# Neighbour sums with 128 slot rows: classes spread in two halves, W turned by four DMAs, slot stage two sums from the end

### What is the reference?

```python
h = relu(layernorm(x))                       # x: 1354 x 512
q = h[sub] @ Wq.T + bq                       # pairs (sub, obj): 10000, 8 heads of 64
k = h[obj] @ Wk.T + bk
att = (q * k).sum(-1) / sqrt(64)
scores = zeros(8, n, n); scores[:, sub, obj] = att
scores = where(adj == 0, -inf, scores)       # adj: 1354 x 1354, under 2% ones
scores[:, i, i] = 1e-7
out = x + (softmax(scores, axis=2).sum(0) / 8) @ h
```

### What was edited?

- The spread is cut in two halves; the first stands in SP's queue ahead of the loads of adj tiles 3 to 10, the second behind the load of tile 6. The classes go to DRAM from ACT's queue.
- `pick` reads the test's product out of PSUM; ACT's copy is gone. One sum matmul stands between two batches instead of two.
- W is split in halves as it lies (ACT `high_w`, DVE `low_w`, 128x2048 each, two of each), and turned by four DMA transposes of 512 KB in SP's queue, ahead of the stores. PE's 32 transposes are gone.
- The ring of kept sums has six places instead of four.
- The slots are numbered in the sum of tile 9 and their rows projected in the sum of tile 10, one tile later each. Constants and the first weights come after the test on DVE; the overflow count comes earlier, and so does the read of its flag at the end.

```diff
-    AHBUF = 4
+    AHBUF = 6
...
+            sp.wait_ge(class_stored, 16)
+            spread(0)
             for t in range(ABUF, T):
                 load_a(t)
+                if t == SPREAD_TILE:
+                    spread(1)
...
+            sp.wait_ge(bits_done, 1)
+            for s, ready in enumerate((w_high, w_low)):
+                for n in range(2):
+                    sp.wait_ge(ready, n + 1)
+                    sp.dma_start(w_parts[:, n, s, :, :, :].rearrange("p o c e -> p (o c) e"), w16[:, n, s, :],
+                                 transpose=True).then_inc(w_turned[n], 16)
...
+            keep_a(TEST_TILE + 1)
+            act.wait_ge(w_in, 32)
...
+            high_w(0)
+            high_w(1)
+            keep_ah(TEST_TILE)
+            square_w(0)
+            square_w(1)
+            keep_a(TEST_TILE + 2)
+            keep_ah(TEST_TILE + 1)
+            square_w(2)
+            square_w(3)
+            keep_a(TEST_TILE + 3)
+            keep_ah(TEST_TILE + 2)
...
                     for b in range(BATCHES):
                         test(b)
-                        n = min(2 * b + 2, 2 * T)
-                        sum_neighbours(t, n, min(n + 2, 2 * T))
+                        sum_neighbours(t, b + 2, b + 3)
...
-            t = SLOT_TILE
+            t = T - 2
...
+            sum_neighbours(t, 0, 8)
             pe.wait_ge(counts_ready, 1)
             nc.tensor.matmul(p_base, before16[0:EP, :], hit_part[:], start=True, stop=True).then_inc(base_done, 1)
-            sum_neighbours(t, 12, 2 * T)
+            sum_neighbours(t, 8, 14)
             pe.wait_ge(tops_ready, 1)
             pe.wait_ge(onehot_ready, 1)
             add_slots()
+            sum_neighbours(t, 14, 2 * T)
+            t = T - 1
...
             turn_parts(0, parts_sub)
-            sum_neighbours(t, 12, 16)
+            sum_neighbours(t, 8, 10)
+            pe.wait_ge(w_turned[0], 32)
             project(p_q, 0, 0, CC, 0)
...
-            sum_neighbours(t, 0, 6)
+            sum_neighbours(t, 10, 13)
...
-                V.tensor_tensor(picked, tested[:, b % 4, :], picked, ALU.mult).then_inc(test_picked, 1)
+                V.tensor_tensor(picked, p_w[b % 2][:], picked, ALU.mult).then_inc(test_picked, 1)
...
             candidates()
+            low_w(0)
+            low_w(1)
+            constants()
+            weights(0)
             plain_rows(0)
             plain_rows(1)
-            for k in range(0, 4):
-                low_w(k)
+            plain_rows(2)
             weights(1)
-            plain_rows(2)
             plain_rows(3)
-            for k in range(4, 8):
-                low_w(k)
             plain_rows(4)
+            weights(2)
             plain_rows(5)
-            weights(2)
             plain_rows(6)
```

More of the change, by code:

```diff
@@ L63, in build @@
     TEST_TILE = 5
-    TURN_W = {6: (0, 4), 7: (4, 8)}
     COUNTS = {1: (1, 2), 2: (2, 4), 3: (4, 6), 4: (6, 8), 5: (8, T)}
-    SLOT_TILE = 8
+    SPREAD_TILE = 6
     LATE = 9
-    AHBUF = 4
-    assert SLOT_TILE + 3 == T and LATE + 2 == T
+    AHBUF = 6
+    assert LATE + 2 == T
     WHOLE = 12582912.0
@@ L153, in build @@
         late = w_space[:, 0:2 * CC * H].rearrange("p (k h) -> p k h", h=H)
-        w_parts = w_space[:, 2 * CC * H:4 * CC * H].bitcast(fp16).rearrange("p (n c s h) -> p n c s h", n=2, c=CC, s=2)
+        w_parts = w_space[:, 2 * CC * H:4 * CC * H].bitcast(fp16).rearrange("p (n s o c e) -> p n s o c e", n=2, s=2, o=CC, e=P)
         space16 = w_space[:, :].bitcast(fp16)
@@ L164, in build @@
         at += P
-        tested = space16[:, at:at + 4 * BATCH * P].rearrange("p (b e) -> p b e", b=4)
-        assert at + 4 * BATCH * P <= 8 * CC * H
+        assert at <= 8 * CC * H
         w_square = sb("w_square", [P, CC])
@@ L174, in build @@
         a16 = sb("a16", [P, T, N], fp16)
+        w16 = a16[:].rearrange("p t n -> p (t n)")[:, 0:4 * CC * H].rearrange("p (n s k) -> p n s k", n=2, s=2)
+        W16_TILES = (4 * CC * H + N - 1) // N
         a_t = sb("a_t", [P, TBUF, T, P], fp16)
@@ L225, in build @@
         h_sub, h_obj, n_row = (late[:, k, :] for k in range(3))
-        x_sub = sb("x_sub", [P, H])
-        ah_sub = sb("ah_sub", [P, H])
+        x_sub, ah_sub = late[:, 6, :], late[:, 7, :]
         hs_t = sb("hs_t", [P, 2, CC, 2, P], fp16)
@@ L234, in build @@
         count_sub = sb("count_sub", [P, 1])
-        prod = sb("prod", [P, CC, P])
+        prod = late[:, 4, :].rearrange("p (o e) -> p o e", e=P)
         mx = sb("mx", [P, HEADS])
@@ L242, in build @@
         wts = sb("wts", [P, 2])
-        y = sb("y", [P, H])
+        y = late[:, 5, :]
         zero_w = sb("zero_w", [P, 1])
@@ L290, in build @@
         class_stored = sem("class_stored")
-        class_spread = sem("class_spread")
+        class_spread = [sem(f"class_spread{n}") for n in range(2)]
         ident_ready = sem("ident_ready")
@@ L301, in build @@
         test_done = sem("test_done")
-        test_kept = sem("test_kept")
         test_picked = sem("test_picked")
@@ L313, in build @@
         h_stored = sem("h_stored")
-        w_turned = sem("w_turned")
         w_high = sem("w_high")
-        w_kept = sem("w_kept")
+        w_low = sem("w_low")
+        w_turned = [sem(f"w_turned{n}") for n in range(2)]
         w_squared = sem("w_squared")
@@ L718, in _, with spread @@
                 sp.dma_start(diag[0:LAST, FULL:T], own[FULL * P:N, :]).then_inc(diag_in, 16)
-            sp.wait_ge(class_kept, 1)
-            sp.dma_start(pair_dram[0:2 * TESTED * P, :].rearrange("(e i) o -> e (i o)", i=P),
-                         class_rows[:]).then_inc(class_stored, 16)
+            def spread(n):
+                a, b = n * TESTED, (n + 1) * TESTED
+                sp.dma_start(onehot[:, a:b, :].rearrange("p e i -> p (e i)"),
+                             pair_dram[a * P:b * P, :].rearrange("(o n) i -> o (n i)", o=1).broadcast_to(
+                                 [P, TESTED * P])).then_inc(class_spread[n], 16)
+            sp.wait_ge(class_stored, 16)
+            spread(0)
             for t in range(ABUF, T):
                 load_a(t)
[L724 to L727, removed]
+                if t == SPREAD_TILE:
+                    spread(1)
             for n, b in enumerate((bq, bk)):
@@ L752, in _ @@
                 store(u)
-                if u == SLOT_TILE - 2:
+                if u == 4:
                     sp.wait_ge(weights_ready, len(GROUPS))
@@ L812, in _, with high_w @@
         def _(act):
-            def keep_w(k):
-                act.wait_ge(w_turned, k + 1)
-                nc.scalar.activation(w_parts[:, k // CC, k % CC, 0, :], p_w[k % 2][:], ACT.Copy,
+            def high_w(n):
+                nc.scalar.activation(w16[:, n, 0, :], w_raw[:, n, :, :].rearrange("p o c -> p (o c)"), ACT.Copy,
                                      scale=W_SPLIT).then_inc(w_high, 1)
@@ L889, in powers @@
                 last.then_inc(power_ready, 1)
[L891 to L895, removed]
             act.wait_ge(class_turned, 1)
             nc.scalar.activation(class_rows[:], p_class, ACT.Copy).then_inc(class_kept, 1)
+            act.wait_ge(class_kept, 1)
+            act.dma_start(pair_dram[0:2 * TESTED * P, :].rearrange("(e i) o -> e (i o)", i=P),
+                          class_rows[:]).then_inc(class_stored, 16)
             powers()
@@ L910, in _ @@
             count_a(0)
-            for t in range(1, SLOT_TILE):
+            for t in range(1, TEST_TILE + 1):
                 keep_a(t)
-                if t == TEST_TILE:
+                if t == TEST_TILE - 1:
                     act.wait_ge(a_masked, T)
@@ L916, in _ @@
                         act.dma_start(w_raw[:, n, :, :], w.rearrange("(o p) c -> p o c", p=P)).then_inc(w_in, 16)
[L917 to L921, removed]
-                    count_a(u)
[L923 to L930, removed]
-            act.wait_ge(a_counted, T)
-            for m in range(CC):
-                square_w(m)
+                for u in range(*COUNTS[t]):
+                    count_a(u)
+                keep_ah(t - 1)
+            keep_a(TEST_TILE + 1)
+            act.wait_ge(w_in, 32)
+            act.wait_ge(any_ready, T - 1)
+            act.wait_ge(a_counted, T)
+            act.wait_ge(a_turned, W16_TILES)
+            high_w(0)
[9 more added lines that the diff above has]
+            keep_ah(TEST_TILE + 2)
+            keep_a(TEST_TILE + 4)
             nc.scalar.activation(warm[:], zero_w[:], ACT.Exp)
-            keep_ah(SLOT_TILE)
-            keep_a(SLOT_TILE + 2)
+            keep_ah(TEST_TILE + 3)
+            keep_a(TEST_TILE + 5)
             keep_hs(0)
@@ L954, in _ @@
         def _(pe):
[L955 to L964, removed]
             def turn_a(t):
@@ L1005, in test @@
                 if b >= 2:
-                    pe.wait_ge(test_kept, b - 1)
+                    pe.wait_ge(test_picked, b - 1)
                 nc.tensor.matmul(p_w[b % 2][:], packed, onehot[:, b * BATCH:(b + 1) * BATCH, :], start=True,
```

(96 more changed lines are left out.)

### Where does the old version spend its time?

One profiled execution on the slowest core, in us unless ns is written; L12 is line 12 of the kernel. 1 busy time (PEld: TensorE's weight loads), 2 busy tenths in 40 slices (PEclk: granted clock), 3 DMA queues, 4 the chain that ended last, 5 costly groups with the idle time before them and its releaser, 6 DMA issues.

```text
span 136.0 us, 1945 instructions
## 1 busy us (share of the span) xinstructions
PE 94.3 (69%) x638; PEld 52.3 (38%) x638; DVE 93.3 (69%) x279; ACT 71.6 (53%) x128; POOL 63.4 (47%) x62
## 2 busy tenths in 40 slices
PE   0000357659989999599409978879696799999500
PEld 0000323014445454355306445543262478765100
DVE  2788999999729779756692559489628961257970
ACT  4067899980499999887213254289822331002000
POOL 4677778788788888400057777500017202000300
PEclk9999999977999999999975799999779999999975
DMA  2999984898799999960008001708404362000014
GB/s 42 356 374 308 363 218 113 287 319 294 252 303 379 367 402 396 396 217 0 0 0 309 1 0 44 270 1 311 155 0 131 107 231 77 5 0 2 5 49 124
DMA packets 12253, 24.50 MB, mean 180 GB/s; under 512 B 4086, under 2 KB 4222, under 8 KB 12111
## 3 DMA queue, kind: packets, MB, share of 16 engines
q1 hardware_dynamic: 9183, 21.01, 44.3%
q10 hardware_dynamic: 1056, 2.10, 4.1%
q0 software_dynamic: 2000, 1.22, 3.7%
HBM read 16.25 MB, written 8.19 MB: 180 GB/s over the span
## 4 chain that ended last, share of the span: by engine, by line
DVE 33%; PE 31%; DMA 19%; ACT 7%; issue 6%; SPq 1%; DVEq 1%; ACTq 0%
PE p_ah L985 15%; DMA w_space<-pair_dram 10%; DMA a_space<-in_adj_dram 5%; ACT ht L842 4%; DMA xt<-in_x_dram 4%; PE p_s L1052 4%; DVE o_t L1393 3%; DVE a L1344 3%; PE p_w L962 3%; DVE w_space L1247 2%; DVE o_t L1397 2%; PE p_w L1007 2%; DVE stats L1305 2%; DVE h_parts L1337 2%; PE p_w L1164 1%
## 5 line engine op out<-in xcount | busy, mean ns | idle before, releaser
L985 PE MATMUL p_ah<-h_parts,a_t 128*128 128x512 f16 (+3 forms) x242 | 64.6, 411 | 5.3 <-ACT a_t L858 4.5
L772 POOL DMA_INDIRECT adj_at<-in_adj_dram,pair_at_i x35 | 41.9, 1197 | 12.0 <-issue 10.4
L985 PEld LDWEIGHTS p_ah<-h_parts,a_t 128*128 128x128 f16 (+3 forms) x242 | 24.2, 105 | 33.0 <-issue 6.7
L772 POOL DMA_INDIRECT adj_cand<-in_adj_dram,cand_at_i x14 | 14.0, 1001 | 17.1 <-DVE cand_at_i L1282 13.2
L972 PE MATMUL p_tr<-ident,a 128*128 128x128 f16 (+3 forms) x121 | 8.9, 225 | 11.5 <-DVE a L1344 9.2
L867 ACT ACTIVATE hs_t<-a 128x1354 f16<-128x1354 f16 (+1 forms) x11 | 14.6, 1330 | 0.5
L876 ACT ACTIVATE ah<-p_ah 128x512 f32<-128x512 f32 x9 | 5.3, 591 | 17.7 <-PE p_ah L985 8.2
L856 ACT ACTIVATE a_t<-p_tr 128x1280 f16<-128x1280 f16 (+1 forms) x11 | 13.1, 1188 | 1.9 <-PE p_tr L972 1.9
L972 PEld LDWEIGHTS p_tr<-ident,a 128*128 128x128 f16 (+3 forms) x121 | 7.8, 103 | 14.5 <-DVE a L1344 9.6
L1344 DVE TENSOR_SCALAR a<-a_space 128x1354 f16<-128x1354 f32 (+1 forms) x11 | 9.6, 880 | 3.5 <-DMA a_space<-in_adj_dram 3.3
L1349 DVE SCALAR_TENSOR_TENSOR w_space<-p_w,w_space 128x512 f16<-128x512 f32 x8 | 5.3, 688 | 8.1 <-ACT w_space L816 8.1
(11 more groups left out here) (207 smaller groups left out, 134.0 us busy)
## 6 DMA issues: line engine op xcount, KB each, us to landing
a_space<-in_adj_dram SPq DMA_DIRECT2D x10, 677.0 KB, 6.6
w_space<-pair_dram SPq DMA_DIRECT2D x1, 2816.0 KB, 13.2
out_dram<-o_t SPq DMA_DIRECT2D x10, 256.0 KB, 2.4
ah_dram<-ah SPq DMA_DIRECT2D x9, 256.0 KB, 2.8
xt<-in_x_dram SPq DMA_DIRECT2D x2, 1024.0 KB, 6.9
h_dram<-h_parts SPq DMA_DIRECT2D x2, 1024.0 KB
a_space<-in_L_gnn_Wq_dram ACTq DMA_DIRECT2D x1, 1024.0 KB, 8.7
a_space<-in_L_gnn_Wk_dram ACTq DMA_DIRECT2D x1, 1024.0 KB, 11.0
```

Of the source, the lines that this page charges most:

```text
L772: return pool.indirect_dma_start(dst, None, flat(adj), bass.IndirectOffsetOnAxis(ap=at, axis=0))
L985: last = nc.tensor.matmul(p_ah[t % 2][0:r, :], a_t[0:rows(j), t % TBUF, j, 0:r], half[0:rows(j), j, :], start=(n == 0), stop=(n == 2 * T - 1))
```

### How fast was the old version?

| what | us |
|---|---|
| median of the runs | 137.95 |
| the profiled execution, its own time | 137.86 |
| its span | 136.0 |
| PE busy | 94.3 (69%) |
| DVE busy | 93.3 (69%) |
| ACT busy | 71.6 (53%) |
| spread of the classes (2816 KB), from issue to landing | 13.2 |
| store of a tile of out, from issue to landing | 2.4 |
| store of a tile of the sums (ah), from issue to landing | 2.8 |

### What was predicted before the run?

It took PE's in-order queue and DVE's slot-finding work to set the end behind the test; 5.5 + 2.7 + 2 + 0.7 = 11 us, less 1 us for the DMA transposes, gave 10 us, so 128.0 us, range 123.5 to 134.0.

### Did it help?

Run time went down by 8.3%.

The changed kernel takes 126.78 us (median of 4 runs, 125.86 to 127.96) against 137.81 us (137.32 to 138.5) before: ratio 0.917, 95% interval 0.910 to 0.925. A ratio in this document compares the fast runs alone of a kernel and of the kernel before in the same session, so it differs by up to 0.007 from the quotient of the medians. The profiled execution of the changed kernel took 127.96 us, the longest of its four; its span is 126.2 us (136.0 before), so the profiles show 9.8 of the 11.0 us.

The account below looks back on a forecast made before the run.

Parts of the forecast that it names:

- The test starts 1.5 us earlier.: Start of the test: only about 1.5 us earlier than 57.4, as adj loads come later but PE has tiles in hand.
- A pick out of PSUM costs 0.69 us, the loop 8 us, candidates near 67.: Test loop on DVE: picks cost about 0.69 us like the other float32 PSUM read, loop 8 us, candidates near 67.
- The split of W costs DVE 5 us.: W's split on DVE: estimated 5 us for two wide pieces, where the eight pieces took 5.3 us.
- PE loses a wait of 4.2 us for a kept sum, and the slow sums behind it.: PE behind the test: a 4.2 us wait removed, and about 1.7 us from eight sums taking 3.57 instead of 1.89.
- DVE's own work sets the count of the slots, at 91 us, 5.5 us earlier, with PE waiting a little.: Count of the slots: W, constants, weights and seven plain rows keep DVE until about 91, 5.5 us earlier; PE waits a little.
- The DMA transposes delay the stores, 1 us.: SP's queue: four DMA transposes, which no row prices, delay the stores behind them, taking 1 us off the gain.
- From the count to the turned rows the gather sets the time, 7.5 us instead of 10.2.: Slots counted to gathered rows turned: the gather sets the time, about 7.5 us instead of 10.2.
- Behind that 2 us on the chain and 0.7 us for the flag.: Behind the turned rows: 14 sums instead of 32, about 2 us of them on the chain; earlier flag read gives 0.7.
- The other side: transposes hold SP's queue for 30 us or more.: SP's queue: stores wait until about 100, ring and output buffers fill, time about 141; slower by over 0.5% given 0.05.
- the first term: Ahead of the count of the slots: the count comes 5.5 us earlier, DVE-bound.
- The second: From the count to the turned rows: 2.7 us gained, about 7.5 us instead of 10.2.

### Why was the prediction right, and which of its steps missed?

The prediction said 128.0 us (123.5 to 134.0); measured were 126.78. The main cause of the outcome: the stage that numbers the slots and projects their rows now stands one tile later among the neighbour sums, and PE comes to it early enough. With that stage alone put back, and with it the overflow count (at most 1.8 us of the difference), the kernel took 134.19 us, 7.4 us more. But the place is worth this only with a PE that is in time: on the kernel before, the stage moved alone gave 2.0 us (135.45), as PE then reached the count of the slots at 101.7 us instead of 96.4. What brought PE forward was the ring of six kept sums (4.1 us: 133.5 to 129.41 us, with W on PE) and the W transposes off PE (2.6 us: 129.41 to 126.78). Test out of PSUM, spreads and DVE's order together are the 2.0 us that are left between 135.45 and 133.5, which is not clear of the noise.

Point by point:

- *The test starts 1.5 us earlier.* It started at 57.1 us in the profiled execution instead of 57.4, and at 55.9, 55.8 and 54.0 in three others with the same program up to there. That scatter of 3 us is wider than the step, so it is neither confirmed nor refuted. DVE had the one-hots ready and waited 1.9 us for PE's packed rows: PE's own sums, not the spread in two halves, ended last.
- *A pick out of PSUM costs 0.69 us, the loop 8 us, candidates near 67.* A pick took 0.68 us, the eleven 6.7 us, the candidates were known at 66.9. This step was right. The loop is shorter although DVE's pick is dearer (0.43 us from ACT's copy before), as a batch took 0.75 us before, with two sums of PE in it, and takes 0.61 now.
- *The split of W costs DVE 5 us.* It took 4.49.
- *PE loses a wait of 4.2 us for a kept sum, and the slow sums behind it.* That wait is gone where it stood, but PE stood 5.2 us for a kept sum two tiles later, and the 22 sums behind that took 6.05 us instead of 4.91.
- *DVE's own work sets the count of the slots, at 91 us, 5.5 us earlier, with PE waiting a little.* This step failed. DVE was done earlier, at 88.8 us, and the count came at 93.7. The 14 lookups of the candidates on GpSimd, one behind the other from 67.4 us on, ended at 88.7, and the last landed at 93.2. Before the change the last was issued at 86.3 us and landed 5.1 us later, at 91.4, while DVE looked at it only at 95.8: no wait showed them. The way from the known candidates to the count thus fell only from 27.5 to 26.8 us. With seven lookups of the fourteen and a ring of eight the count came at 87.6 us and the time was 123.27 us; with the ring of eight and all fourteen it was 128.09.
- *The DMA transposes delay the stores, 1 us.* The mechanism was right; no run priced it by itself. The first store was issued at 75.5 us, ACT waited 7.8 us for it and PE 5.2 us. That cost nothing beyond the lookups, as PE came to the count at 93.3 us, level with them: the ring of eight took the 5.2 us away and the time did not fall. What did cost was not foreseen: the lookups took 20.4 us from first to last instead of 16.8 with W turned by PE. Of that, 2.9 us are the first two, which ran beside DVE's two wide operations that split W (2.89 and 1.87 us; the next two, with transposes still in flight, 0.95 and 0.94).
- *From the count to the turned rows the gather sets the time, 7.5 us instead of 10.2.* It took 6.1, and the gather did not set it alone: the rows landed at 99.7 us, and PE came out of its own sums at 99.8. Two things made it shorter. Before, ten sums stood between the count and the slots and took 3.98 us, partly at the lower clock; now six stand there and take 1.46. And before, the rows had landed at 104.9 us but PE turned them at 106.6, when the overflow count was read; now it is read in time.
- *Behind that 2 us on the chain and 0.7 us for the flag.* Together 3.0 us (29.4 to 26.4). The sums on the chain fell from 5.2 to 3.1 us, and the read of the flag, 0.75 us of the chain before, is off it.
- *The other side: transposes hold SP's queue for 30 us or more.* They held it for 10.9 us, 2.4 of them waiting for DVE.

So 5.5 + 2.7 + 2.7 - 1 = 9.9 us was forecast and 2.6 + 4.2 + 3.0 = 9.8 was found in the profile. The total agrees partly by luck: the first term came out at half of its size, since the lookups on GpSimd, which nobody waited for before, and PE's stand for the kept sum were left out of it. The second was too small by 1.5 us, and that made up for it.

The Trainium skill ("Advanced Engine Details and Errata", X-Bar Transpose (TRN2)) says that transpose DMAs are as fast as regular ones on this chip. This case's trace does not agree: while the last two were in flight the DMA engines were 0.98 busy and moved 187 GB/s; plain transfers at 1.05 moved 401 GB/s in the kernel before. The two rows (window, us, busy time and count of PE, PEld, DVE, ACT and POOL, granted clock, DMA share, GB/s), changed kernel and kernel before:

```profile
72.00:77.00 5.00, 5.00 (x31) 2.39 (x28) 4.51 (x17) 0.00 (x0) 3.78 (x5) 1.00 0.98 187
```

```profile
48.00:57.00 9.00, 7.92 (x62) 4.36 (x59) 7.95 (x28) 8.73 (x14) 6.87 (x5) 1.00 1.05 401
```

What stays open: whether test, spreads and DVE's order gave anything, as their 2.0 us are not clear of the noise; what the place is worth without the overflow count; and how much the lookups would gain if DVE's wide split of W stood behind them. That the split slows them is read from the traces, where every kernel with it shows the same two slow lookups, and no run moved it.

### What carries over to other kernels?

When a stage with a long tail of small steps stands in a queue of bulk work, put it as late as that queue allows, so that little bulk is left behind it; but work out first when the queue comes to its first wait, as the late place pays back only what the engine is early (2.0 us here with a late PE, 7.4 with an early one). Before forecasting that a wait shrinks, list all chains that meet at its end, those too that nobody waits for now: no wait showed the 14 lookups before, and they became the limit. Bulk DMAs that are given to an idle queue stand ahead of the next stores in it: price that. And look at what DVE does while GpSimd issues indirect DMAs: in these traces they were slow beside wide DVE operations, not beside busy DMA engines.

### What did the runs show of the hardware?

- A DMA transpose of 512 KB held SP's queue for 2.0 to 3.2 us and landed in 4.6 to 5.7 us; the kernel with four of them has 20,717 DMA packets against 12,253 before.
- Indirect DMAs of one value per partition took GpSimd 2.89 and 1.87 us beside two DVE operations of 128x2048 (67.1 to 71.6 us), and 0.95 and 0.94 us right behind them, at a DMA share of 1.03 and 1.05. In the kernel before two took 2.25 and 1.84 us beside DVE operations of 128x5632 in float16, and the one between them 0.94, all three at a DMA share of 1.06. That GpSimd is held up by the wide DVE operations is a reading that fits all eight traces; it was not tested by a run.
- The 14 lookups of the candidates landed 4.3 us after their issue (median) in the changed kernel and 3.0 to 3.1 us after it in the kernels without DMA transposes.
- A stand of PE of 5.2 us was followed by a stretch at the lower of the clock's two levels (granted 0.51 of 2.4 GHz from 82.4 to 84.0 us in the changed kernel): eleven transposes on PE took 1.33 us instead of 0.78. Behind a stand of 8.2 us six sums took 2.72 us instead of 1.46, and just so behind one of 2.6 us (seven lookups, ring of eight).
- A read of 128x512 float32 out of PSUM by DVE took 0.68 us with the float16 operand beside it, against 0.43 us for the same operation with both operands float16 in SBUF: 0.25 us a batch more for DVE, and 0.6 us of ACT saved.
